# Routed cross-attention block: multiply-add norm, routing weights normalised per expert, gate logits in four transposed strips

## The diff under test

- The second norm is rows * rstd + shift where it was (rows - mean) * rstd. The shift, -mean * rstd, is now worked out for both norms of every group.
- The routing weights are stored as the picked scores alone. Their sum over each gathered row, 1e-20 and the reciprocal are worked out for each expert (`weight_sum`), and the reciprocal is multiplied in by `weigh`; the factor 2.5 * tanh(g_ffn) goes into the square of the hidden rows.
- The gate holds the gate weights (128x32) in the array and streams the 128 tokens of a tile; tile j writes partitions 32j to 32j+31 of PSUM, in its own strip of columns of the array. ScalarE takes the sigmoid of this into SBUF, TensorE transposes it into the other columns of the same PSUM bank (after `pv` of the step's first tile), and ScalarE copies it to `scores`.

```diff
         xt_in_psum = sem("xt_in_psum")
         xt_ready = sem("xt_ready")
         gate_ready = sem("gate_ready")
+        scores_t_ready = sem("scores_t_ready")
+        scores_in_psum = sem("scores_in_psum")
         scores_ready = sem("scores_ready")
         routed = sem("routed")
         x1_stored = [sem(f"x1_stored_{i}") for i in range(2)]
...
             def norm(c, cols):
-                first = slice(max(cols.start, J), cols.stop)
-                with_first = cols.stop > J
                 pool.tensor_scalar(ve[:, cols], mv[c % 2][:, cols, 1], EPS, None, op0=ALU.add).then_inc(norm_self, 1)
+                wait(pool, rstd_ready, norms[0])
+                pool.tensor_scalar(neg[:, cols], mv[c % 2][:, cols, 0], -1.0, None, op0=ALU.mult).then_inc(norm_self, 1)
                 norms[0] += 1
-                if with_first:
-                    wait(pool, rstd_ready, norms[1])
-                    pool.tensor_scalar(neg[:, first], mv[c % 2][:, first, 0], -1.0, None, op0=ALU.mult).then_inc(norm_self, 1)
-                    norms[0] += 1
-                pool.wait_ge(norm_self, norms[0])
-                power = pool.tensor_tensor(rstd[c % 2][:, cols], ve[:, cols], minus_half[:, cols], ALU.pow)
-                if with_first:
-                    power.then_inc(norm_self, 1)
-                    norms[0] += 1
-                    pool.wait_ge(norm_self, norms[0])
-                    pool.tensor_tensor(shift[c % 2][:, first], neg[:, first], rstd[c % 2][:, first], ALU.mult).then_inc(rstd_ready, 1)
-                else:
-                    power.then_inc(rstd_ready, 1)
-                norms[1] += 1
+                pool.wait_ge(norm_self, 3 * norms[0] - 1)
+                pool.tensor_tensor(rstd[c % 2][:, cols], ve[:, cols], minus_half[:, cols], ALU.pow).then_inc(norm_self, 1)
+                pool.wait_ge(norm_self, 3 * norms[0])
+                pool.tensor_tensor(shift[c % 2][:, cols], neg[:, cols], rstd[c % 2][:, cols], ALU.mult).then_inc(rstd_ready, 1)
             def norm_apply(b):
                 pool.wait_ge(rstd_ready, b + 5)
                 wait(pool, rows_stored[b % ROWS_RING], 16 * (b // ROWS_RING))
                 for j in range(J):
-                    last = pool.tensor_scalar(rows[b % ROWS_RING][:, j, 0:D], rows_all[:, b * J + j, :], mv[b % 2][:, j, 0:1],
-                                              rstd[b % 2][:, j:j + 1], op0=ALU.subtract, op1=ALU.mult)
+                    last = pool.tensor_scalar(rows[b % ROWS_RING][:, j, 0:D], rows_all[:, b * J + j, :], rstd[b % 2][:, j:j + 1],
+                                              shift[b % 2][:, j:j + 1], op0=ALU.mult, op1=ALU.add)
                 last.then_inc(xn_ready, 1)
-            norms = [0, 0]
+            norms = [0]
             pool.wait_ge(stats1_ready, 1)
             norm(-3, slice(J, J + 1))
             pool.wait_ge(stats1_ready, 2)
...
                 nc.scalar.copy(xt_all[:, dc, b * TG:b * TG + TG], xt_bank(b, dc)).then_inc(xt_ready, 1)
             def score(b, par):
-
-
                 act.wait_ge(gate_ready, b + 1)
+                nc.scalar.activation(scores_t[par][:, :], bank[7][:, 0:P], ACT.Sigmoid).then_inc(scores_t_ready, 1)
+
+            def copy_scores(b, par):
+                act.wait_ge(scores_in_psum, b + 1)
                 wait(act, routed, b - 1)
-                nc.scalar.activation(scores[par][:, :, :].rearrange("p j e -> p (j e)"), bank[7][:, 0:J * E],
-                                     ACT.Sigmoid).then_inc(scores_ready, 1)
+                nc.scalar.copy(scores[par][:, :, :].rearrange("p j e -> p (j e)"), bank[7][:, P:2 * P]).then_inc(scores_ready, 1)
             def step(s, h, live):
                 now, prev, prev2 = live
...
                     score(s - 2, h)
                 if now:
                     sigmoid(s, 1)
+                if prev2:
+                    copy_scores(s - 2, h)
                 if more:
                     normed_queries(s + 1, 1 - h, 0)
                     normed_queries(s + 1, 1 - h, 1)
...
             score(GROUPS - 2, 0)
+            copy_scores(GROUPS - 2, 0)
             for c in range(2):
                 relu(0, c)
                 square(0, c)
...
             square(0, 2)
             follow(GAP[1])
             score(GROUPS - 1, 1)
+            copy_scores(GROUPS - 1, 1)
             follow(GAP[2])
...
                 pe.wait_ge(params_loaded, 32)
                 pe.wait_ge(xt_ready, 2 * b + 2)
-                for j in range(J):
-                    for dc in range(DC):
-                        last = nc.tensor.matmul(bank[7][:, j * E:j * E + E], xt_all[:, dc, (b * J + j) * P:(b * J + j) * P + P],
-                                                gwT[:, dc, :], start=(dc == 0), stop=(dc == DC - 1))
+                for dc in range(DC):
+                    for j in range(J):
+                        last = nc.tensor.matmul(bank[7][E * j:E * j + E, 0:P], gwT[:, dc, :],
+                                                xt_all[:, dc, (b * J + j) * P:(b * J + j) * P + P],
+                                                start=(dc == 0), stop=(dc == DC - 1), tile_position=(0, E * j))
                 last.then_inc(gate_ready, 1)
+
+            def transpose_scores(b, par):
+                pe.wait_ge(scores_t_ready, b + 1)
+                nc.tensor.transpose(bank[7][:, P:2 * P], scores_t[par][:, :], ident[:, :]).then_inc(scores_in_psum, 1)
             def step(s, h, live):
                 now, prev, prev2 = live
...
                 if now:
                     qk(s, h, 1)
                     pv(s, h, 0)
+                if prev2:
+                    transpose_scores(s - 2, h)
+                if now:
                     qk(s, h, 2)
                     pv(s, h, 1)
                 if now:
...
             gate(GROUPS - 2, 0)
             pe.wait_ge(sig_ready, TILES)
             up_chunk(0, 0)
+            transpose_scores(GROUPS - 2, 0)
             up_chunk(0, 1)
             fill(GAP[0])
             transpose_rows(GROUPS - 1, 1, 0)
             transpose_rows(GROUPS - 1, 1, 1)
             fill(GAP[1])
             gate(GROUPS - 1, 1)
+            transpose_scores(GROUPS - 1, 1)
             fill(GAP[2])
             pe.wait_ge(tables_set, 10)
             prefixes()
...
                 V.tensor_scalar(sel_all[:, b * J + 1:b * J + J + 1, :], exp_out[:, :, 0:E], BIG / 2, None,
                                 op0=ALU.is_ge).then_inc(sel_ready, 1)
-                do(V.scalar_tensor_tensor(picked[:, :, :], exp_out[:, :, 0:E], BIG / 2, sc[:, :, :], op0=ALU.is_ge, op1=ALU.mult))
-                do(V.tensor_reduce(pick_sum[:, :], picked[:, :, :], AX.X, ALU.add))
-                do(V.tensor_scalar(pick_sum[:, :], pick_sum[:, :], 1e-20, None, op0=ALU.add))
-                do(V.reciprocal(pick_inv[:, :], pick_sum[:, :]))
-                V.scalar_tensor_tensor(rows[b % ROWS_RING][:, :, D:ROW], picked[:, :, :], wscale[:, 0:1],
-                                       pick_inv[:, :].unsqueeze(2).to_broadcast([P, J, E]), op0=ALU.mult,
+                V.scalar_tensor_tensor(rows[b % ROWS_RING][:, :, D:ROW], exp_out[:, :, 0:E], BIG / 2, sc[:, :, :], op0=ALU.is_ge,
                                        op1=ALU.mult).then_inc(routed, 1)
             def step(s, h, live):
...
                 V.tensor_scalar(relu_e[:, :], bank[5][:, 0:P], 0.0, None, op0=ALU.max).then_inc(he_read, 1)
                 dve.wait_ge(he_read, e + 1)
                 wait(dve, ye_in_psum, e - 1)
-                V.tensor_tensor(h_e[r % 2][:, :], relu_e[:, :], relu_e[:, :], ALU.mult).then_inc(he_ready, 1)
+                V.scalar_tensor_tensor(h_e[r % 2][:, :], relu_e[:, :], wscale[:, 0:1], relu_e[:, :], op0=ALU.mult,
+                                       op1=ALU.mult).then_inc(he_ready, 1)
+
+            def weight_sum(e, r):
+
+                do(V.tensor_reduce(pick_sum[:, :], xe[r % RING][:, D:ROW], AX.X, ALU.add))
+                do(V.tensor_scalar(pick_sum[:, :], pick_sum[:, :], 1e-20, None, op0=ALU.add))
+                own.mark(V.reciprocal(pick_inv[:, r % RING:r % RING + 1], pick_sum[:, :]))
             def weigh(e, r):
                 dve.wait_ge(ye_in_psum, e + 1)
+                own.wait()
                 if e >= RING:
                     dve.wait_ge(scattered[sum_of(e)], scattered_by(e - RING))
-                V.tensor_scalar(y_e[r % RING][:, :], bank[6][:, 0:D], xe[r % RING][:, D + e:D + e + 1], None,
-                                op0=ALU.mult).then_inc(ye_ready, 1)
+                V.tensor_scalar(y_e[r % RING][:, :], bank[6][:, 0:D], xe[r % RING][:, D + e:D + e + 1], pick_inv[:, r % RING:r % RING + 1],
+                                op0=ALU.mult, op1=ALU.mult).then_inc(ye_ready, 1)
             copy_rows_T(0, 0)
+            weight_sum(0, 0)
             for e in range(E + 1):
                 if e < E:
                     hidden(e, e)
                     if e + 1 < E:
                         copy_rows_T(e + 1, e + 1)
```

(7 more changed lines are left out.)

## What the kernel has to compute

```python
x = x + tanh(g_xattn) * xattn(layernorm(x), ctx, ctx)     # sigmoid(QK/8) V
n = layernorm(x)                                          # (4096, 256)
# the mixture, on n
scores = sigmoid(n @ gate_w.T)                            # (4096, 32)
scores_c = scores + bias                                  # used to choose only
# best 4 of 8 groups by the sum of their 2 best, then the best 4 experts in them
_, topk_idx = top_k(masked(scores_c), 4)
topk_w = scores[topk_idx]
topk_w = 2.5 * topk_w / (topk_w.sum(-1) + 1e-20)
# each expert takes at most its first 128 tokens
h  = relu(xe @ up_w.T) ** 2                               # (32, 128, 128)
ye = h @ down_w.T                                         # (32, 128, 256)
routed = sum over a token's experts of topk_w * ye
shared = (relu(n @ shared_up.T) ** 2) @ shared_down.T
x = x + tanh(g_ffn) * (routed + shared)
```

## Baseline

| | before |
|---|---|
| time, median of 3 runs (lowest to highest) | 306.47 us (304.76 to 309.34) |
| the profiled execution: its own time, its span | 306.32 us, 304.6 us |
| mean granted TensorE clock | 0.951 |
| busy, share of the span: TensorE matmuls | 81% |
| VectorE / GpSimd / ScalarE | 54% / 54% / 43% |
| chain that ended last: TensorE, GpSimd, issue, DMA | 51%, 16%, 14%, 9% |
| gate matmuls (L671), all 128 | 15.7 us busy |
| `norm_apply` (L402), all 32 | 39.3 us busy, 1239 ns each |

### One profiled run, no edit

The page is one execution under the profiler, slowest core; times in us unless marked ns, Lnnn a source line. Parts: engine busy times, 40 slices in busy tenths (PEclk is TensorE's granted clock), DMA queues, the critical chain, the costliest instruction groups (busy, mean ns, idle before and its releaser), DMA issues.

```text
span 304.6 us, 4671 instructions
## 1 busy us (share of the span) xinstructions
PE 245.6 (81%) x1513; PEld 185.9 (61%) x1513; DVE 165.6 (54%) x680; ACT 130.1 (43%) x231; POOL 163.7 (54%) x169
## 2 busy tenths in 40 slices
PE   0795697979778898979978888898897899999830
PEld 0452464646445564777757777686786698888620
DVE  3264258798984876857756344544543545263110
ACT  2876154556564634444863233133223315463410
POOL 4418644546291826610156877778877786346110
PEclk9998597999997999979999999999999999999985
DMA  6978161939574632160624777868786875499994
GB/s 197 393 306 289 49 199 46 322 110 311 194 229 148 208 128 89 64 232 9 208 79 112 153 180 162 161 157 181 153 185 163 167 171 90 55 356 238 220 198 73
DMA packets 36919, 53.19 MB, mean 175 GB/s; under 512 B 3104, under 2 KB 28320, under 8 KB 36896
## 3 DMA queue, kind: packets, MB, share of 16 engines
q1 hardware_dynamic: 26528, 39.79, 40.1%
q0 software_dynamic: 10368, 13.11, 25.9%
HBM read 30.98 MB, written 21.91 MB: 174 GB/s over the span
## 4 chain that ended last, share of the span: by engine, by line
PE 51%; POOL 16%; issue 14%; DMA 9%; ACT 4%; DVE 3%; SPq 1%; POOLq 0%; DVEq 0%
PE psum L639 11%; PE psum L651 11%; PE psum L755 9%; PE psum L746 9%; POOL xe L443 6%; PE psum L671 5%; DMA second_sum<-y_e,tok_id 4%; PE psum L662 4%; POOL out L450 4%; POOL second_sum L450 3%; DMA xe<-tok_rows,tok_id 3%; ACT sig_all L620 2%; POOL rows L402 2%; DMA gin<-gates 1%; DVE stats L873 1%
## 5 line engine op out<-in xcount | busy, mean ns | idle before, releaser
L755 PE MATMUL psum<-sdT,hT 128*128 128x256 f32 x256 | 59.2, 381 | 1.3 <-ACT hT L542 1.3
L746 PE MATMUL psum<-xs,su 128*128 128x512 f32 x192 | 52.1, 414 | 1.3 <-ACT relu_h L537 1.3
L755 PEld LDWEIGHTS psum<-sdT,hT 128*128 128x128 f32 x256 | 47.2, 190 | 7.5 <-ACT hT L542 1.8
L443 POOL DMA_INDIRECT xe<-tok_rows,tok_id x32 | 33.7, 1053 | 30.0 <-DVE tok_id L1019 20.5
L639 PE MATMUL psum<-c,q 64*128 64x256 f32 x256 | 39.5, 433 | 9.6 <-ACT q L486 9.6
L556 ACT ACTIVATE rows_all<-psum,tg 128x256 f32<-128x256 f32 x32 | 15.2, 475 | 60.4 <-PE psum L755 60.4
L746 PEld LDWEIGHTS psum<-xs,su 128*128 128x128 f32 x192 | 35.4, 193 | 8.8 <-ACT relu_h L537 1.7
L402 POOL TENSOR_SCALAR rows<-rows_all,mv,rstd 128x256 f32<-128x256 f32 x32 | 39.3, 1239 | 0.9
L1041 DVE TENSOR_SCALAR y_e<-psum,xe 128x256 f32<-128x256 f32 x32 | 15.5, 484 | 43.9 <-PE psum L790 42.5
L494 ACT ACTIVATE sig_all<-psum 128x1024 f32<-128x1024 f32 x32 | 32.7, 1022 | 14.6 <-PE psum L639 13.6
L651 PE MATMUL psum<-sig_all,ct 128*64 128x256 f32 x256 | 37.9, 420 | 0.0
(11 more groups left out here) (100 smaller groups left out, 360.1 us busy)
## 6 DMA issues: line engine op xcount, KB each, us to landing
ct<-expert_w SPq DMA_DIRECT2D x32, 256.0 KB, 3.2
tok_rows<-rows SPq DMA_DIRECT2D x8, 576.0 KB, 3.8
ct<-ctx_cols SPq DMA_DIRECT2D x8, 512.0 KB, 5.4
out<-rows_all SPq DMA_DIRECT2D x8, 512.0 KB, 4.7
second_sum<-zeros SPq DMA_DIRECT2D x8, 512.0 KB, 5.8
out<-rows_all POOLq DMA_DIRECT2D x8, 512.0 KB, 13.7
rows_all<-x SPq DMA_DIRECT2D x7, 512.0 KB, 6.6
c<-ctx_rows SPq DMA_DIRECT2D x7, 512.0 KB, 5.4
```

What stands on the lines that cost most here:

```text
L443: pool.indirect_dma_start(xe[e % RING][:, :], None, tok_rows, bass.IndirectOffsetOnAxis(ap=tok_id[:, e:e + 1], axis=0)).then_inc(gathered[ ...
L746: last = nc.tensor.matmul(bank[c % 2][:, :], su2[a][:, dc, c * P:c * P + P], rows_part, start=(i == 0), stop=(i == 3 * DC - 1))
L755: last = nc.tensor.matmul(bank[2 + j % 2][:, 0:D], hT[:, c, j * P:j * P + P], sdT[:, c, :], start=(c == 0), stop=(c == HC - 1))
```

## Measured

New time over old: 0.9485, so faster.

| | before | after |
|---|---|---|
| time, median (lowest to highest) | 307.9 us (304.76 to 310.57), 4 runs | 289.69 us (289.03 to 291.06), 4 runs |
| ratio, 95% interval | | 0.9485 (0.9409 to 0.9561) |
| the profiled execution: span | 304.6 us | 287.5 us |
| GpSimd busy | 163.7 us | 144.1 us |
| first prefix matmul after the routing | 143.0 us | 124.8 us |

The change made the kernel faster by 5%. The first stage gave all of the gain: the first prefix matmul, which comes when the last group is routed, starts 18.2 us earlier, while from there to the end of the span 161.6 us became 162.7.

What follows compares the result with a forecast made beforehand. The prediction took the first-stage loop through GpSimd's norm, not TensorE, to bound the kernel. It summed 306.5 + 1.3 (added negation and shift) + 1.6 (slower steps after longer waits) to about 309.4 us, range 302 to 315 us.

Steps and rivals of the forecast that it cites:

- the four large operations of the norm: GpSimd's norm in the first stage: the four operations keep their shape and were taken to keep their time.
- a quicker multiply-add: GpSimd's norm: 0.3 us less for each of 32, up to 9 us, 297 us; faster by over 2% had 0.14.
- the likeliest case: Whole kernel: no change beyond 2%, about 309.4 us; chance 0.62.
- The loop: First stage: transposes, `pv`, `qk`, fourth tile's `pv`, statistics, GpSimd's norm, transposes again set a step; TensorE does not set the pace.
- that saving: TensorE's gate, first stage: at most 1.90 us a group less a transpose, which only lengthens the wait.
- The negation and shift that three groups gained: Loop of the first stage, last three groups: 0.23 + 0.20 us each added, 1.3 us in all.
- The last gate: Last gate: nothing hides its sigmoid, which takes back what its strips save.
- A longer wait: TensorE in the first stage: waits estimated 0.8 us longer bring one or two more slow steps, say 1.6 us.
- VectorE's residuals: VectorE, first stage: scores a good microsecond later but four small operations fewer, so residuals come about when they did.
- the weight sums: Expert stage: the new sums on VectorE fit into its waits for TensorE.

Runs made afterwards that it cites:

- the direct gate: The kernel after with the gate of before put back (tokens in the array, no strips, no transpose of the scores): 287.57 us, ratio 0.9405.

## Afterwards

### Why the prediction was wrong: the subtract on GpSimd

**The main cause.** The kernel became faster by 5% because GpSimd's norm of the rows lost its subtract. (rows - mean) * rstd took 1239 ns for a tile of 128x256, rows * rstd + shift takes 568: 2.7 us less for each group of four tiles (4 x 0.67), in the operation that TensorE's transposes waited for in every step of the first stage. The matmul that opens the tables of the experts' tokens, right behind the first stage, started at 124.8 us instead of 143.0; what follows it took 162.7 us instead of 161.6. With that part of the change alone the kernel took 290.18 us (ratio 0.9488, interval 0.9387 to 0.9589), with all of the change 289.69 (0.9485, 0.9409 to 0.9561), and with all of the change but that part 308.29 (1.0043, 0.9987 to 1.0100). In a kernel that normalised the four tiles of a group in four forms, subtract then multiply took 1236 ns, multiply then subtract 1237, add then multiply 566, multiply then add 558. So it is the subtract, not the order, not a fused multiply-add, and not where the scalars lie.

The Trainium skill (GPSIMD Engine Reference, section 3.1 on elementwise work) gives about 1.8 cycles an element at 1.2 GHz as GpSimd's best case, which is, as an estimate, 0.38 us for 256 elements. The forms without a subtract took 0.56 us for the whole operation, about half as much again as the estimate; those with one took 1.24 us, over three times the estimate, and there the measurement decides.

**The step that failed.** The prediction said that the four large operations of the norm keep their shape and took them to keep their time. They were the largest item on the loop that sets a step, 4.84 us of it for a group, and the change replaces these very operations; yet the old price was carried over, and no row or run showed it for the new form. Measured in its place were 2.20 us for a group. The prediction had named a quicker multiply-add as the way to a faster kernel, at 0.3 us less for each of 32 operations, 297 us (32 x 0.3 is 9.6 us, where it wrote up to 9). The direction was that, the size was 0.67 us, and the likeliest case was built without it.

**What held.** The loop was read rightly: GpSimd's norm, not TensorE, set the pace. The gate with the strips is down from 1.90 to 0.57 us a group, and with the norm left as before that saving bought no time that can be measured: waits ahead of the transposes of 2.44 and 2.89 us became 3.10 and 3.96. The negation and shift that three groups gained cost 0.47 us each, where 0.43 was forecast. The last gate gave its saving back, as forecast: from the end of the shared expert's piece before it to the start of the next TensorE spent 1.71 us before and 1.83 after, since the gate's sigmoid, which also starts 0.63 us after the gate's end, behind ScalarE's work on that piece, and the transpose now stand in between.

**What held only with the norm of before.** A longer wait was to cost TensorE's clock in one or two more steps. In the six steps from the second group's transposes to the seventh's, TensorE's waits ahead of them averaged 2.02 us in the kernel before and 2.99 with the strips, the new weights and the old norm. The granted clock over the eight transposes behind the wait and the attention product between them was below 1.00 in two of these steps before (0.55 and 0.68) and in three then (0.59, 0.50 and 0.58); 0.50 is the lower of its two levels, 1.2 GHz, all through. But no loss of time against the kernel before could be measured (ratio 1.0043), and the length of a wait does not say which step is hit: in the kernel before, the clock fell behind a wait of 2.14 us and not behind one of 2.44, and with the norm put back it fell behind one of 3.11 and not behind two of 3.10. The kernel after has waits of 1.28 us on average, and two such steps (0.50 and 0.60), behind its two long waits of 2.83 and 3.20 us.

VectorE's residuals were to come about when they did. With the norm of before they did: in each of the six steps VectorE's residual of the fourth tile started 0.05 us after TensorE had ended that tile's last attention product (`pv`), as it did in five of six before. In the kernel after it starts 2.42 and 1.96 us behind that in two of the six, and with the norm alone changed 2.28, 1.57 and 1.55 us behind in three, so VectorE is the next link that can hold the loop. With the direct gate and the new weights the largest lag was 1.30 us, and the kernel took 287.57 us (285.56 to 289.51). With the strips and the routing weights of before it was 3.54 us, and the kernel took 294.31 (292.90 to 295.96). So once the norm is short, and with the strips, the routing's shorter work on VectorE is worth some 5 us (ratio 0.9652, interval 0.9559 to 0.9746, against 0.9485, 0.9409 to 0.9561, with it; the intervals just touch). That the lag is how this comes about is read from one trace of each kernel and not tested by itself.

**What stays open.** No run shows a gain by the strips. Whether they cost time beside the new weights stays open: the ratios 0.9405 (0.9318 to 0.9491) without and 0.9485 with them have overlapping intervals. That the weight sums, about 0.5 us of VectorE for each expert, fit into its waits is not shown either: from the first matmul of the token tables to the end, the three traces with the sums took 162.7, 163.5 and 166.3 us, and the four without 161.6 to 163.1.

### What to carry to other kernels

When a change replaces the very operation that sets the loop, its price is the first question, and the old row does not answer it: equal shape and equal count of operations are no proof of equal time on GpSimd. If no row prices the new form, give both prices a real chance instead of carrying the old one over. Here a saving on the engine that waits became a longer wait. Once the bound is lifted, look at once at the engine next in the loop, here VectorE, which a later input can make the new bound.

### What the hardware showed unexpectedly

A two-operation tensor_scalar on GpSimd over 128x256 floats took 1232 to 1239 ns on average with a subtract, in either place, and 558 to 568 ns with an add there; negating 4 or 8 columns of numbers so that the add can be used took 0.23 to 0.26 us. With the operands of the gate exchanged and four strips of 32 columns of the array, its 16 matmuls went from 1.90 us to 0.57, 3.3 times as fast; the transpose of the scores takes back 0.26 us of that.
